# Attention stage of a fused cross-attention and mixture-of-experts kernel: split first loads, values projected batch by batch, scores taken one step ahead

## The chip, the cores and the metric

One core of a Trainium2 chip. The metric is the device time of one execution in microseconds (us); lower is better. All inputs lie in HBM when the kernel starts.

## What is computed

The input x has 4 batches of 1024 tokens with 256 values each, in fp32. Cut to what matters, the reference is:

```python
x = x + cross_attention(layernorm(x), ctx, mask)   # 16 heads of 16, 77 context rows of 192, softmax over 77
x = x + ffn(layernorm(x))

def cross_attention(x, context, mask):
    q = x @ Wq; k = context @ Wk; v = context @ Wv             # split into 16 heads
    scores = where(mask, q k^T / 4, -max)
    return (softmax(scores) @ v) @ Wo

def ffn(x):                                                      # 1024 wide
    out = down_s(silu(gate_s(x)) * up_s(x))                      # shared expert, all tokens
    # 7 routed experts, the two best by softmax(x @ router), weighted
    return out + sum_e combine[:, e] * expert_e(x)
```

## The kernel before, in words

The 4096 tokens are 32 tiles of 128. **Phase A** (attention, both layernorms, the router's logits) runs over these tiles as a software pipeline. Then come 16 blocks of 256 tokens for the shared expert, then the routed experts, 256 gathered tokens at a time. The feed-forward matmuls split each fp32 operand into a high and a low part (lines 637 and 623). They are the larger part of the kernel, and the change does not touch them.

Each engine runs its own hand-written program, and semaphores join them. In phase A every program is a sequence of **steps**. Step i calls `step(s, has, tile)` with s = i mod 4. `has(o)` says whether tile i + o exists, `tile(o)` is its number, and each engine's program names the stages in a fixed order. There is no planner: the order within a step is the order of the code, and each engine takes its instructions strictly in that order.

The stages of one tile n are spread over the steps as follows.

- Step n-2: VectorE takes the statistics of x (`norm_stats`, L872 and L875), and GpSimd makes the deviation of them (`deviation`, L378 to L383).
- Step n-1: ScalarE normalises x (L688, seen as L681), TensorE transposes it (L520), ScalarE copies it to `both_T` (L706, seen as L678), TensorE makes the query (`query`, L514), VectorE copies it to `qT` (L923).
- Step n: TensorE makes the scores twice. `score` (L483) has tokens on the partitions, and VectorE takes the maximum of each head from it (`maximum`, L881 to L886). `score_T` (L491) has context rows on the partitions. The maxima are transposed (L568) and copied by ScalarE to `top_T` (L700), and `subtract_top` (L498) takes them off inside PSUM. Then ScalarE makes four exponentials into `probT` (L710).
- Step n+1: `attend` (L507) multiplies with the values, ScalarE copies the result to `o_s` (L697), TensorE transposes it back (L572), VectorE divides by the sums into `att` (L913).
- Step n+2: `att` is transposed (L520), copied, and multiplied with Wo (L598).
- Step n+3: VectorE adds x (L896) and takes the statistics of the sum, and GpSimd makes its deviation.
- Step n+4: ScalarE normalises it, TensorE transposes it and makes the router's logits (L589). SyncE stores the rows, the transposed rows and the sum.

TensorE's order within step i of before is: `score` and `score_T` of tile i; `attend` of i-1; the transposes of `att` (i-2), of the normalised x (i+1) and of the normalised sum (i-4); the transpose of the maxima of i; the four back transposes of i-1; `subtract_top` of i; the query of i+1; the router of i-4; Wo of i-2. ScalarE's order is: normalise x (i+1), normalise the sum (i-4), `o_s` (i-1), `top_T` (i), `both_T`, four exponentials of i. One copy to `both_T` takes the transposed rows of two tiles, i+1 and i-4.

PSUM banks 0 to 3 (G0 and on) hold the scores, later the attention output and the transposes. Banks 4 to 7 (S0 and on) hold the transposed scores, and in parts the results of Wo and of the router, which is why the router waits for the second exponential of the step (line 585):

```python
if has(-LX):
    pe.wait_ge(ac_rows, tile(0) + 2)
    if has(0):
        pe.wait_ge(ac_exp, 4 * tile(0) + 2)
```

**The start.** SyncE's queue loads all constants in one transfer (L290), the token numbers, four x tiles (L293), and pads. ScalarE's queue loads the context with both projections (Wk and Wv) in one transfer, then the mask twice (L675). TensorE waits for all three of these, projects the keys of all batches (L466), then the values of all four batches (L471), and only then begins step -1. VectorE makes constants (L828 to L832), the mask's helpers and the keys (`key_values`, L838 to L861), and lays out the values (L865, L867). `raw`, in which the context lay, is then loaded with the shared expert's weights (L300), and GpSimd splits them into high and low parts, one piece a step (L402, L404).

**The end of phase A.** The last steps have fewer stages. SyncE waits for the stores of the tiles, loads the first transposed block, and the shared expert begins (L637).

## Time and profile before

| | before |
|---|---|
| median of 3 runs | 1235.01 us |
| lowest and highest run | 1230.3 and 1235.88 us |
| the profiled execution's own time | 1236.33 us |
| its span, first to last instruction | 1234.1 us |
| mean granted TensorE clock, share of 2.4 GHz | 0.984 |
| instructions | 29970 |

The three runs differ by 5.6 us. Phase A takes about 287 us of the span, and the feed-forward part the rest. PE is TensorE's matmuls and PEld its weight loads, DVE is VectorE, ACT is ScalarE, POOL is GpSimd, SP is SyncE. L-numbers are lines of the kernel. A line can be that of a helper: all of ScalarE's copies stand under L678 and its normalisations under L681.

### The profile page before, as it was taken

The numbers are of one execution on the slowest core, as the hardware profiler recorded it, in microseconds if no ns is written. First come the engines' busy times: TensorE is split into PE (matmuls) and PEld (weight loads), VectorE is DVE, ScalarE is ACT, GpSimd is POOL, SyncE is SP. The second block draws the span as 40 slices with busy tenths as digits, with TensorE's granted clock in tenths as the row PEclk, the third lists the DMA queues.
The fourth block names the chain that finished last, engine by engine and source line by source line (L and its number), as shares of the span: only waits on it lengthen the run. The fifth ranks groups of instructions, "written<-read, shape, count | busy, mean of one in ns | idle before, by whom it ended". The sixth has DMA issues, their size and how long they took to land.

```text
span 1234.1 us, 29970 instructions
## 1 busy us (share of the span) xinstructions
PE 1182.3 (96%) x11595; PEld 1124.2 (91%) x11596; DVE 590.5 (48%) x1297; ACT 455.2 (37%) x809; POOL 360.2 (29%) x473
## 2 busy tenths in 40 slices
PE   6999999987999999999999999999999999999995
PEld 3777878767999999999999999999999999999995
DVE  4566666643743333336335545534435435443432
ACT  0466656643522233224223333422324324332231
POOL 1233444330077600002322322322332232233222
PEclk9999999987999999999999999999999999999998
DMA  4232323224252211113311414141213221121121
GB/s 159 76 97 88 92 87 90 87 72 150 65 142 52 36 41 51 51 43 95 76 22 29 137 22 132 30 128 30 34 31 119 38 34 20 31 34 30 22 33 17
DMA packets 66296, 80.98 MB, mean 66 GB/s; under 512 B 18088, under 2 KB 60584, under 8 KB 65192
## 3 DMA queue, kind: packets, MB, share of 16 engines
q1 hardware_dynamic: 48832, 41.13, 11.4%
q0 software_dynamic: 16160, 19.22, 9.7%
q10 hardware_dynamic: 1240, 19.75, 4.1%
q8 instruction: 44, 0.72, 0.3%
q14 instruction: 20, 0.16, 0.1%
HBM read 53.26 MB, written 27.03 MB: 65 GB/s over the span
## 4 chain that ended last, share of the span: by engine, by line
PE 90%; issue 3%; DMA 3%; ACT 2%; DVE 1%; POOL 0%; POOLq 0%; ACTq 0%; SPq 0%; DVEq 0%
PE ps L637 47%; PE ps L623 24%; PE ps L491 3%; PE ps L507 3%; PE ps L598 2%; PE ps L520 2%; PE ps L483 2%; PE ps L589 1%; ACT arena L710 1%; PE ps L609 1%; PE ps L572 1%; DMA out_rows<-arena,rows_s 1%; PE ps L498 1%; PE ps L471 1%; DMA mask_k<-in_mask_t 1%
## 5 line engine op out<-in xcount | busy, mean ns | idle before, releaser
L637 PE MATMUL ps<-xT_hi,w_hi 128*128 128x256 f32 x1664 | 472.7, 284 | 0.6 <-DVE arena L954 0.6
L637 PE MATMUL ps<-xT_lo,w_hi 128*128 128x256 f32 x1664 | 472.4, 284 | 0.0
L637 PE MATMUL ps<-xT_hi,w_lo 128*128 128x256 f32 x1664 | 472.3, 284 | 0.0
L739 ACT ACTIVATE arena<-ps 128x512 f32<-128x512 f32 x208 | 124.1, 597 | 539.5 <-PE ps L637 537.7
L637 PEld LDWEIGHTS ps<-xT_hi,w_hi 128*128 128x128 f32 x1664 | 321.0, 193 | 0.8 <-DVE arena L954 0.8
L637 PEld LDWEIGHTS ps<-xT_lo,w_hi 128*128 128x128 f32 x1664 | 321.0, 193 | 0.0
L637 PEld LDWEIGHTS ps<-xT_hi,w_lo 128*128 128x128 f32 x1664 | 320.9, 193 | 0.0
L954 DVE TENSOR_TENSOR arena<-arena,ps 128x512 f32<-128x512 f32 x208 | 142.9, 687 | 337.2 <-PE ps L637 334.8
L426 POOL DMA_INDIRECT out_rows<-arena,rows_s x74 | 121.8, 1646 | 432.4 <-DVE rows_s L977 387.3
L623 PE MATMUL ps<-w_hi,hid_hi 128*128 128x256 f32 x832 | 240.0, 288 | 0.2 <-issue 0.2
L623 PE MATMUL ps<-w_lo,hid_hi 128*128 128x256 f32 x832 | 236.8, 285 | 0.0
L623 PE MATMUL ps<-w_hi,hid_lo 128*128 128x256 f32 x832 | 236.7, 285 | 0.0
L623 PEld LDWEIGHTS ps<-w_hi,hid_hi 128*128 128x128 f32 x832 | 161.0, 194 | 0.6 <-issue 0.6
L623 PEld LDWEIGHTS ps<-w_hi,hid_lo 128*128 128x128 f32 x832 | 161.0, 193 | 0.0
L623 PEld LDWEIGHTS ps<-w_lo,hid_hi 128*128 128x128 f32 x832 | 160.9, 193 | 0.0
L678 ACT ACTIVATE hid_hi<-arena 128x512 fp32r<-128x512 f32 x208 | 130.1, 625 | 60.9 <-DVE arena L954 60.9
L948 DVE TENSOR_TENSOR hid_lo<-arena,hid_hi 128x512 fp32r<-128x512 f32 x208 | 142.8, 687 | 5.1
L440 POOL DMA_INDIRECT arena<-xn_d,slots_g x72 | 74.2, 1030 | 173.0 <-DMA slots_g<-table_d 141.5
L416 POOL DMA_INDIRECT table_d<-pay,pos x64 | 66.3, 1036 | 81.6 <-DVE routes L1053 62.4
L976 DVE TENSOR_SCALAR arena<-ps,slots_m 128x256 f32<-128x256 f32 x72 | 31.5, 480 | 109.7 <-PE ps L623 100.9
L710 ACT ACTIVATE arena<-ps 77x512 f32<-77x512 f32 x128 | 65.4, 590 | 7.3 <-PE ps L498 3.8
L378 POOL TENSOR_SCALAR mv<-mv 128x1 f32<-128x1 f32 x64 | 14.2, 222 | 160.2 <-DVE mv L875 157.7
(134 smaller groups left out, 1103.0 us busy)
## 6 DMA issues: line engine op xcount, KB each, us to landing
raw<-in_experts ACTq DMA_DIRECT2D x6, 3072.0 KB, 10.5
arena<-in_x SPq DMA_DIRECT2D x64, 128.0 KB, 2.9
raw<-in_experts SPq DMA_DIRECT2D x2, 3072.0 KB, 9.9
x_d<-x SPq DMA_DIRECT2D x32, 128.0 KB, 3.7
xn_d<-xn SPq DMA_DIRECT2D x32, 128.0 KB, 3.0
xT_d<-both_T SPq DMA_DIRECT2D x32, 128.0 KB, 2.1
arena<-xT_d SPq DMA_DIRECT2D x16, 256.0 KB, 2.9
arena<-x_d SPq DMA_DIRECT2D x16, 256.0 KB, 2.9
```

The source lines that it names most:

```text
L416: po.indirect_dma_start(out=table_d, out_offset=bass.IndirectOffsetOnAxis(ap=pos[:, k, t:t + 1], axis=0), in_=pay[:, k, t, :], in_offset=N ...
L426: po.indirect_dma_start(out=out, out_offset=bass.IndirectOffsetOnAxis(ap=rows_s[:, t:t + 1], axis=0), in_=y[:, t, :], in_offset=None, comp ...
L440: po.indirect_dma_start(out=xin[:, t, :], out_offset=None, in_=xn2_d, in_offset=bass.IndirectOffsetOnAxis(ap=slots_g[:, t, 0:1], axis=0)). ...
L491: mm(ps[0:M, S0 + j, cut(q * P, P)], keys[row_group(j), batch, q // 2, cut(q % 2 * M, M)], qT[row_group(j), cut(q // 2 * P, P)], start=q = ...
L507: i = mm(ps[row_group(c), G0, cut(n * P, P)], vals[0:M, batch, 4 * n + c, :], probT[0:M, j, cut((2 * half + e) * P, P)], start=True, stop= ...
L623: i = mm(ps[:, Y_BANK + t, 0:D], a[:, f, cut(t * P, P)], w[par][:, cut(o, D)], start=f == 0 and n == 0, stop=f == FT - 1 and n == 2)
L637: i = mm(ps[:, bank, cut(f * BLK, BLK)], w[par][:, cut(o, P)], a[:, k, :], start=k == 0 and n == 0, stop=k == KT - 1 and n == 2)
L678: return nc.scalar.activation(dst, src, ACT.Copy)
L710: nc.scalar.activation(probT[0:M, j, :], ps[0:M, S0 + j, :], ACT.Exp, scale=HD ** -0.5).then_inc(ac_exp, 1)
L739: nc.scalar.activation(gate[:, p % 2, :], ps[:, GATE + p % 2, :], ACT.Silu).then_inc(b_silu[p], 1)
L948: V.tensor_tensor(hid_lo[:, pair, :], hid[:, pair, :], hid_hi[:, pair, :].bitcast(F32), ALU.subtract).then_inc(b_hlo[p], 1)
L954: V.tensor_tensor(hid[:, cut(2 * p, 2), :].rearrange("p f n -> p (f n)"), gate[:, p % 2, :], ps[:, UP + p % 2, :], ALU.mult).then_inc(b_h[ ...
```

## The change

- The first loads are split and put in another order. SyncE's queue: x tile 0; the first 640 constant columns (identity and Wq); x tile 1; the other constants; x tiles 2 and 3; the token numbers. ScalarE's queue: the mask twice, Wk, the context, Wv, as five transfers. The context and Wv now lie in `routes`, Wk in `raw`.
- TensorE projects the keys, then begins with step -2. The values are projected one batch at a time: batch 0 behind the query of tile 0 (step -2), batches 1 to 3 at the ends of steps 0 to 2. VectorE lays them out likewise.
- The statistics, the deviation, the normalisation, the query, `score` and the maximum of a tile are all made one step earlier than before. `score_T`, `subtract_top` and the exponentials stay in step n. `qT` and `probT` have two slots each for this. `top_T` and `minus` move into the memory of `hid_lo`.
- TensorE's order in step i is now: `score` of i+1; `score_T` of i; `subtract_top` of i; `attend` of i-1; the transposes of `att` (i-2), of x (i+2), of the sum (i-4) and of the maxima (i+1); the back transposes of i-1; the router of i-4; the query of i+2; Wo of i-2; in steps 0 to 2 the values of one batch.
- ScalarE's order is now: normalise x (i+2), normalise the sum (i-4), exponentials 0 and 1 of i, `o_s` (i-1), `both_T`, `top_T` (i+1), exponentials 2 and 3 of i.
- GpSimd makes the deviation of x (tile i+3) before that of the sum (tile i-3).
- SyncE loads the shared expert's weights once the keys are made, no longer also once the values are projected.

The core of the diff:

```diff
@@ SyncE
-            sp.dma_start(consts_s[:], consts).then_inc(ld_const, 16)
+            load_x(0)
+            sp.dma_start(consts_s[:, 0:FIRST_CONSTS], consts[:, 0:FIRST_CONSTS]).then_inc(ld_query, 16)
+            load_x(1)
+            sp.dma_start(consts_s[:, FIRST_CONSTS:], consts[:, FIRST_CONSTS:]).then_inc(ld_const, 16)
+            load_x(2)
+            load_x(3)
             sp.dma_start(token_s[:], token_no).then_inc(ld_const, 16)
-            for i in range(UNROLL):
-                sp.dma_start(xa[:, i, :], x[cut(i * P, P), :]).then_inc(ld_xa[i], 16)
...
-            sp.wait_ge(pe_vals, 1)
             sp.wait_ge(dv_keys, 1)
             sp.dma_start(raw[:], experts[0]).then_inc(ld_raw0, 16)
@@ GpSimd
             def step(s, has, tile):
+                if has(3):
+                    po.wait_ge(dv_ag1, tile(3) + 1)
+                    apart(po)
+                    deviation(mv1[:, (s + 1) % 2, :], po_eps1, po_pow1, po_dev1, tile(3) + 1)
                 if has(-3):
...
-                if has(2):
-                    po.wait_ge(dv_ag1, tile(2) + 1)
@@ TensorE
-            pe.wait_ge(ld_ctx, 16 * CTX_LOADS)
+            pe.wait_ge(ld_keys, 32)
...
+            def project_values(b):
                 for k, kp in ((0, P), (1, DC - P)):
-                    last = mm(ps[0:M, S0 + b, 0:D], ctx_s[0:kp, k, cut(b * M, M)], wkv_s[0:kp, 1, k, :],
+                    last = mm(ps[0:M, S0 + 2, 0:D], ctx_s[0:kp, k, cut(b * M, M)], wv_s[0:kp, k, :],
                               start=k == 0, stop=k == 1)
...
-                    score(batch(0))
+                    score(batch(1), (s + 1) % 2)
+                if has(0):
...
-                    score_T(batch(0))
+                    score_T(batch(0), s % 2)
+                    pe.wait_ge(ac_top, tile(0) + 1)
+                    subtract_top()
                 if has(-1):
...
                     i.then_inc(pe_back, 1)
-                if has(0):
-                    pe.wait_ge(ac_top, tile(0) + 1)
-                    if tile(0) == 0:
-                        pe.wait_ge(dv_minus, 1)
-                    subtract_top()
-                if has(1):
-                    pe.wait_ge(ac_rows, tile(1) + 1)
-                    query(s % 2)
                 if has(-LX):
-                    pe.wait_ge(ac_rows, tile(0) + 2)
+                    pe.wait_ge(ac_rows, tile(0) + 3)
                     if has(0):
                         pe.wait_ge(ac_exp, 4 * tile(0) + 2)
...
                     last.then_inc(pe_r, 1)
+                if has(2):
+                    pe.wait_ge(ac_rows, tile(2) + 1)
+                    if has(1):
+                        pe.wait_ge(ac_top, tile(1) + 1)
+                    query(s % 2)
+                    if tile(2) == 0:
+                        pe.wait_ge(ld_values, 16)
+                        project_values(0)
                 if has(-2):
...
+                if has(1) and 0 < tile(1) < B:
+                    pe.wait_ge(ac_exp, 4 * tile(0) + 3)
+                    project_values(tile(1))
@@ ScalarE
-            for dst, src in ((raw[:, cut(0, 2 * B * M + 4 * D)], ctx_w),
-                             (mask_s[:], mask.rearrange("b k -> (b k)").unsqueeze(0).partition_broadcast(P)),
+            for dst, src in ((mask_s[:], mask.rearrange("b k -> (b k)").unsqueeze(0).partition_broadcast(P)),
                              (mask_k[0:M, :], mask_t)):
-                ac.dma_start(dst, src).then_inc(ld_ctx, 16)
+                ac.dma_start(dst, src).then_inc(ld_mask, 16)
+            ac.dma_start(raw[:, cut(0, 2 * D)], ctx_w[:, cut(2 * B * M, 2 * D)]).then_inc(ld_keys, 16)
+            ac.dma_start(context[:, 0:2 * B * M], ctx_w[:, 0:2 * B * M]).then_inc(ld_keys, 16)
+            ac.dma_start(context[:, 2 * B * M:], ctx_w[:, KEY_COLS:]).then_inc(ld_values, 16)
...
+                if has(0):
+                    ac.wait_ge(pe_st, tile(0) + 1)
+                    soften(0, s % 2)
+                    soften(1, s % 2)
                 if has(-1):
                     ac.wait_ge(pe_o, tile(-1) + 1)
                     copy(o_s[:].rearrange("p n t -> p (n t)"), ps[:, G0, :]).then_inc(ac_o, 1)
-                if has(0):
-                    ac.wait_ge(pe_top, tile(0) + 1)
-                    copy(top_T[:], ps[:, G0 + 3, 0:P]).then_inc(ac_top, 1)
...
                     copy(both_T[s % 2][:, part, :], ps[:, G0 + 2, :].rearrange("p (k n) -> p k n", n=P)[:, part, :]).then_inc(ac_rows, 1)
+                if has(1):
+                    ac.wait_ge(pe_top, tile(1) + 1)
+                    copy(top_T, ps[:, G0 + 3, 0:P]).then_inc(ac_top, 1)
                 if has(0):
-                    ac.wait_ge(pe_st, tile(0) + 1)
-                    for j in range(RG):
-                        nc.scalar.activation(probT[0:M, j, :], ps[0:M, S0 + j, :], ACT.Exp, scale=HD ** -0.5).then_inc(ac_exp, 1)
+                    soften(2, s % 2)
+                    soften(3, s % 2)
@@ VectorE
-                if has(0):
-                    maximum(tile(0) + 1)
+                if has(1):
+                    maximum(tile(1) + 1)
...
-                if has(1) and not has(0):
+                if has(2) and not has(1):
+                    constants()
                     key_values()
-                if has(1):
-                    dv.wait_ge(pe_qp, tile(1) + 1)
-                    V.tensor_copy(qT[:], ps[:, G0 + 3, cut(P, D)]).then_inc(dv_qt, 1)
+                if has(2):
+                    dv.wait_ge(pe_qp, tile(2) + 1)
+                    V.tensor_copy(qT[:, s % 2, :], ps[:, G0 + 3, cut(P, D)]).then_inc(dv_qt, 1)
+                if has(2) and tile(2) == 0:
+                    lay_values(0)
+                if has(1) and 0 < tile(1) < B:
+                    lay_values(tile(1))
...
+            key_masks()
+            phase_a(dv, step, -3, TILES + LX - 2)
```

## Rows read from the trace of the kernel before

**Rows 1.** The page, part 1: engine busy (share of the span) x instructions.

```profile
PE 1182.3 (96%) x11595; PEld 1124.2 (91%) x11596; DVE 590.5 (48%) x1297; ACT 455.2 (37%) x809; POOL 360.2 (29%) x473
```

**Rows 2.** Timeline, one step of phase A: start us, us, engine, line, operation [idle before].

```profile
124.99 0.81 PE L483 MATMUL ps<-keys,qT 32*128 32x154 f32 x16
...
125.72 1.11 PE L491 MATMUL ps<-qT,keys 32*77 32x128 f32 x32
...
126.76 1.08 PE L507 MATMUL ps<-arena,vals 77*32 77x128 f32 x32
...
127.78 0.44 PE L520 MATMUL ps<-consts_s,att 128*128 128x128 f32 x2
127.91 0.60 ACT L678 ACTIVATE arena<-ps 128x512 f32<-128x512 f32 x1 [0.58 <-PE ps L507]
...
128.27 0.38 PE L520 MATMUL ps<-consts_s,xn 128*128 128x128 f32 x2
...
128.59 0.62 PE L572 MATMUL ps<-consts_s,arena 128*128 128x128 f32 x4
128.79 0.28 ACT L678 ACTIVATE top_T<-ps 128x128 fp32r<-128x128 f32 x1 [0.28 <-PE ps L568]
128.97 0.59 ACT L678 ACTIVATE both_T<-ps 128x512 f32<-128x512 f32 x1
...
129.15 0.50 PE L498 MATMUL ps<-top_T,minus 32*77 32x128 f32 x16
...
129.61 1.16 PE L514 MATMUL ps<-both_T,consts_s 128*128 128x128 f32 x8
129.70 2.04 ACT L710 ACTIVATE arena<-ps 77x512 f32<-77x512 f32 x4
...
130.92 0.58 PE L589 MATMUL ps<-consts_s,both_T 128*128 128x7 f32 x4
...
131.36 1.11 PE L598 MATMUL ps<-consts_s,attT 128*128 128x256 f32 x4
...
132.40 0.81 PE L483 MATMUL ps<-keys,qT 32*128 32x154 f32 x16
```

**Rows 3.** Waits, 60 to 200 us: us in total, times, longest us.

```profile
ACT arena L681 <- POOL mv L383: 36.3, 19, 2.0
```

**Rows 4.** DMA issues, 0 to 30 us: KB each, us to landing.

```profile
consts_s<-in_consts SPq DMA_DIRECT2D x1, 665.5 KB, 6.2
```

**Rows 5.** Timeline, the start of phase A.

```profile
10.14 5.37 PE L466 MATMUL ps<-raw 128*128 128x308 f32 x8 [10.14 <-DMA mask_k<-in_mask_t]
...
15.44 8.58 PE L471 MATMUL ps<-raw 128*77 128x256 f32 x16
...
19.23 0.99 DVE L859 TENSOR_SCALAR keys<-raw,parity 128x616 f32<-128x616 f32 x2
...
24.68 0.38 ACT L678 ACTIVATE both_T<-ps 128x256 f32<-128x256 f32 x1 [11.03 <-PE ps L520]
...
25.11 2.07 PE L514 MATMUL ps<-both_T,consts_s 128*128 128x128 f32 x8 [0.47 <-ACT both_T L678]
...
27.70 1.41 PE L483 MATMUL ps<-keys,qT 32*128 32x154 f32 x16 [0.52 <-DVE qT L923]
...
35.43 1.41 PE L483 MATMUL ps<-keys,qT 32*128 32x154 f32 x16 [0.52 <-DVE qT L923]
```

**Rows 6.** Timeline of TensorE, the scores of steps 2, 3 and 31, and step 32.

```profile
45.11 0.81 PE L483 MATMUL ps<-keys,qT 32*128 32x154 f32 x16 [0.52 <-DVE qT L923]
...
51.49 0.81 PE L483 MATMUL ps<-keys,qT 32*128 32x154 f32 x16
...
258.34 0.81 PE L483 MATMUL ps<-keys,qT 32*128 32x154 f32 x16
...
264.27 0.58 PE L589 MATMUL ps<-consts_s,both_T 128*128 128x7 f32 x4 [1.27 <-ACT arena L710]
...
265.74 1.81 PE L507 MATMUL ps<-arena,vals 77*32 77x128 f32 x32
```

More of the change, by code:

```diff
@@ L134, in program @@
         top = sb("top", [P, RG, RGP], F32R)
-        top_T = sb("top_T", [P, P], F32R)
-        minus = sb("minus", [P, 4, M], F32R)
         pick = sb("pick", [P, 4])
@@ L500, in subtract_top, with attend @@
                 i.then_inc(pe_st, 1)
-            def attend(batch):
+            def attend(batch, slot):
                 for n in range(4):
@@ L507, in attend @@
                         i = mm(ps[row_group(c), G0, cut(n * P, P)], vals[0:M, batch, 4 * n + c, :],
-                               probT[0:M, j, cut((2 * half + e) * P, P)], start=True, stop=True)
+                               probT[slot][0:M, j, cut((2 * half + e) * P, P)], start=True, stop=True)
                 i.then_inc(pe_o, 1)
```

170 lines of the change are left out of this document (94 added, 76 removed).

## The prediction

> **What bounds the kernel now.** I read the page's engine table first: TensorE is busy for 96% of the span and the next engine for 48% [rows 1]. So only three things can gain: TensorE work taken away, TensorE made to wait less, or TensorE started sooner. The change takes no matmul away, so I read phase A for waits. In the timeline of one step [rows 2] the reader should subtract the start of one group of matmuls from the start of the next. From score to score the step takes 132.40 - 124.99 = 7.41 us, made of score 0.73, score_T 1.04, attend 1.02, the seven transposes up to L572 0.81, back transposes 0.56, subtract_top 0.46, query 1.31, router 0.44 and Wo 1.04.
>
> Two of these are longer than their work. The query is 8 matmul instructions of 128 columns. Its group lasts 1.16 to the end of its last result, and one result comes about 0.2 to 0.3 after the place where a next group may begin (L520 with x is 0.38 long, while TensorE advances by 0.81 / 7 = 0.12 for each of the seven transposes from 127.78 on). That leaves about 0.97 of work, yet the router starts 1.31 after it. What it waits for is the second exponential: L710 starts at 129.70, four take 2.04, so two are done at about 130.8, and the router starts at 130.92. So this wait is worth 1.31 - 0.97 = 0.34 us. The back transposes need 4 x 0.11 = 0.44 and take 0.56: subtract_top stands behind `top_T`, which ends at 129.07. That is worth 0.12. Together 0.46 us a step are lost, and the rest is TensorE's own pace.
>
> The start is a chain of another kind. TensorE first works at 10.14, when the mask's transfer has landed, projects keys for 5.3 us and values for 8.6, and the first scores start at 27.70 [rows 5]. The same score group takes 1.41 at 35.43 and 0.81 at 45.11 [rows 5, 6]. So the clock goes from 1.2 to 2.4 GHz between them, in a stretch in which TensorE has no gap. Waits around `qT` (0.52 each [rows 5]) stand before that stretch.
>
> **The start, step by step.** *First transfers.* Before, constants of 665.5 KB that shared the engines with the context's transfer landed 6.2 us after their issue [rows 4]. Now TensorE needs about 600 KB from ScalarE's queue (mask, Wk, context), issued up to some 2 us later. I take 7.0 us for its start, bounds 5.5 and 10.1 (no gain at all). The Trainium skill speaks against splitting: "DMA: Bandwidth & Descriptors", Bandwidth, gives 341 GB/s for a transfer of 1 MB and 138 for 64 KB, and advises 1 MiB and more. By an estimate from that page the pieces would make the start some 1.3 us later than my 7.0 and the sum smaller by as much. No row here shows split loads.
>
> *Keys and first query.* Keys take until 7.0 + 5.3 = 12.3. VectorE's chain from there to `keys` took 20.22 - 15.44 = 4.8 [rows 5], so the keys are there at 17.1. Then comes `qT` (0.45). Meanwhile TensorE makes the query (2.07) and the values of batch 0 (8.58 / 4 = 2.15), to about 17.7. The first score is at 17.7, ten us sooner than before. But score 0 to score 1 is the same chain through maximum, transposes, query and `qT` that took 7.73 before (27.70 to 35.43), less about 0.7 for the subtraction that stood ahead of the query. So step 0 starts at 17.7 + 7.0 = 24.7.
>
> *Steps 0 to 2.* Step 0 holds the groups of the old step 0, plus the values of batch 1 (2.15), which hide the wait for `qT` (0.5): 24.7 + 7.73 + 2.15 - 0.5 = 34.1. The old step 1 took 45.11 - 35.43 = 9.68. With batch 2's values and the hidden wait that is 11.3, or 45.4 at the end, if the clock rises where it rose before. But TensorE now has no gap from the query of step 0 (about 30.3) on, five us earlier than before (35.43). I take the clock to rise some 3 us sooner, which gives back about half of that and more of the values' time: step 2 starts at 43.7 (bounds 42 and 46). Step 2 takes the old 6.38 [rows 6] plus about one Wo (1.04) for the last values. So step 3 starts at 51.1 against 51.49: **-0.4**, bounds -2.2 and +5. The seven us saved before the first score go into projecting the values at the slow clock inside the steps and into the chain of step -1.
>
> **A full step after.** The pace by rows 2 is score 0.73, score_T 1.04, subtract_top 0.46 (its `top_T` is a step old), attend 1.02: 3.25. Seven transposes 0.81: 4.06. Back transposes 0.44: 4.50. Then router 0.44, query 0.97, Wo 1.04: 6.95 with no wait. What is late next is `both_T`, now right behind the back transposes instead of behind the subtraction too. The last pair of the x and sum transposes starts near 3.73 and lasts 0.38, to about 4.11, the copy takes 0.59 [rows 2], the hand-over 0.05 (24.68 + 0.38 to 25.11 [rows 5]): the router can start at 3.73 + 0.38 + 0.04 + 0.59 + 0.05 = 4.79 and waits 0.29. So the step is 6.95 + 0.29 = **7.2 us instead of 7.4**. The bounds are 6.9 (wait gone) and 7.4 (nothing gained). I take 7.2, since each number is a row at this clock.
>
> ScalarE holds it: exponentials 0 and 1 run from 2.3 to 3.3, `o_s` can start at attend's end plus 0.1 (before: 126.76 to 127.91), so 3.35 to 3.95, before the back transposes want it at 4.06. Its total is unchanged, below 5 us in 7.2. `top_T` ends near 5.0, ahead of the query at 5.2. `qT` is ready near 6.9. The cover before was router and Wo, and is now Wo alone, with 0.2 left. Whoever loses that cover pays at the next score.
>
> There are 26 such steps (4 to 29): the old ones are (258.34 - 51.49) / 28 on average [rows 6]. Gain 26 x 0.2 = **-5.2** (bounds 0 and -13). Step 3 has no router: **-0.1**.
>
> **The end.** Of the old last two full steps (14.8) the score and query of tiles that no longer exist go earlier. Step 30 has no query and no x transposes, and step 31 no score, though score_T still waits for x1. The old step 31 waited 1.27 us for exponentials [rows 6]. I get 5.96 each, bounded by attend, `o_s`, back transposes: 11.9, **-2.9** (bounds -2 and -4). After 265.74 the same chain remains: cost 0. There the clock had just fallen (attend takes 1.81 against 1.08 [rows 2, 6]), and whether it falls again is worth 1.5 either way.
>
> **Costed at nothing.** GpSimd's order: ScalarE waits for it 36.3 us in 19 steps [rows 3], none of it on TensorE's path. Deviation of x first makes that of the sum later by one deviation, which I bound by the longest wait, 2.0 us. Behind ScalarE's wait stand now exponentials 0 and 1, and TensorE's subtraction does not end before 2.2 into the step, which covers it. SyncE: x reloads move a step with their use. The shared weights are issued at 17 instead of 24 and used at step 1, so never waited for. The two slots are memory only.
>
> **Sum.** -0.4 - 0.1 - 5.2 - 2.9 = -8.6. On the profiled execution's 1236.33 that is 1227.7. The median of the runs lies 1.3 lower, 1235.01, and I predict against it: **1226.4 us**.
>
> **The rivals.**
> - *The router does not wait:* `both_T` is in time, or other hand-overs shrink. Step 6.95, so another 26 x 0.27 = 7 us: 1219.4. For: 0.46 is lost now. Against: the row durations add up to 4.79. Chance 0.18.
> - *The wait only changes its name:* router for `both_T` and score for `qT` take the full 0.46, the step stays 7.41. Then start and end remain, -3.4: 1231.6. For: only 0.2 cover is left at `qT`. Chance 0.20.
> - *The split start brings nothing:* the mask's small transfers land at 10.1 as before, and three us go from the sum: 1229.5. For: the mask landed last before [rows 5]. Against: it is now ahead of all other transfers of its queue. Chance 0.10.
> - *Slower:* ScalarE's queue. Its normalisation of the sum waits for GpSimd up to 2.0 us [rows 3], GpSimd now makes that value second, and the first exponentials are queued behind. From the point where this normalisation ends past the subtraction (2.2 into the step), `o_s` and the back transposes slip by as much. A slip of 0.6 over the old step is 26 x 0.6 - 3.4 = +12: 1247. For: the order. Against: ScalarE's last exponential now ends near 6 of the step, so both normalisations can start a step's end earlier. Chance 0.06.
>
> **How the numbers follow.** The forecast has 0.46. A difference of 0.5% (6.2 us) is about what a measurement of this kernel can tell from none: faster means below 1228.8. The forecast's own range is 1222 to 1230, and about four fifths of it lie below that line. Faster: 0.37 + 0.18 + 0.04 of the split start + 0.03 = 0.62. Slower 0.06, same 0.32. The range takes in the missing wait and the renamed wait: 1218 to 1232.
>
> **What the changed profile would show.** A score-to-score distance of 7.2 in steps 4 to 29, no gap between query and the next group, and TensorE's idle before L589's successor ended by ScalarE's `both_T`, near 0.3. First keys matmul near 7, first score near 18, score of step 0 near 25, score of step 2 of 0.8 us near 44. Gate matmuls starting near 278.5 instead of 287.1. The forecast is wrong if the step is 7.4 or more, or if the wait moves to `qT`.

## The result, and the profile after

The changed kernel takes **1216.07 us** (median of 4 runs, 1215.51 to 1216.37), and the kernel before 1232.65 beside it (4 runs, 1230.27 to 1235.88). The ratio is 0.9863, with a 95% interval of 0.9834 to 0.9893, so it is faster by 1.4%. The forecast was 1226.4 with a range of 1218 to 1232. The sign was right. The size was wrong, and the time lies below the range. The forecast was made against 1235.01, the median of the three runs it could see. Against 1232.65 the change gains 16.6 us, where 8.6 was forecast. The profiled execution took 1216.09 us, its span 1214.3.

The page's engine table of the kernel after stands first, as in [rows 1].

```profile
PE 1162.0 (96%) x11595; PEld 1115.4 (92%) x11596; DVE 587.0 (48%) x1297; ACT 457.0 (38%) x810; POOL 359.4 (30%) x473
```

TensorE runs the same 11595 matmuls in 20.3 us less, at an unchanged share of the span. The busy time thus fell by as much as the span. It can't tell work from waiting here: consecutive groups overlap, and a wait shorter than this overlap leaves no gap in the busy time (`wo_first` below shows one of 0.1 us). Where the time went is read by subtracting starts of TensorE's groups, as the prediction did. The first column is the trace behind [rows 1 to 6], the second a later trace of the same kernel before (experiment `before_again`), the third the kernel after.

| stretch, us | before | before, again | after | after - before | forecast |
|---|---|---|---|---|---|
| start to the score of step 3 | 51.49 | 46.46 | 48.31 | -3.2 | -0.4 |
| step 3 | 6.55 | 6.56 | 6.78 | +0.2 | -0.1 |
| 26 full steps (one) | 192.9 (7.42) | 192.9 (7.42) | 182.5 (7.02) | -10.4 | -5.2 |
| steps 30 and 31 | 14.8 | 15.0 | 11.5 | -3.3 | -2.9 |
| step 32 to the first gate matmul | 21.4 | 19.7 | 20.6 | -0.8 | 0 |
| from there to the span's end | 947.0 | 945.3 | 944.6 | -2.4 | 0 |
| span | 1234.1 | 1225.9 | 1214.3 | -19.8 | -8.6 |

Steps 3 to 29 are the same in both traces of before. The start is not, and that has to be kept out of the reading: the second trace is 5.0 us ahead at step 3, 0.25 of it because the loads landed sooner and 4.8 by the clock, as `before_again` shows. The stretches behind step 31 differ too, by 3.3 us together, so the -3.2 of the change there is no more than two traces of one kernel differ by.

**A full step.** The timeline of one step of the kernel after, with what [rows 2] shows of before; columns are start, duration, engine, line, operation, and the idle time before it with its releaser.

```profile
104.24 0.81 PE L495 MATMUL ps<-keys,qT 32*128 32x154 f32 x16
...
104.85 0.60 ACT L708 ACTIVATE xn<-x,mv 128x256 f32<-128x256 f32 x1 [0.83 <-POOL mv L393]
...
104.97 1.06 PE L503 MATMUL ps<-qT,keys 32*77 32x128 f32 x29
...
105.80 0.30 PE L510 MATMUL ps<-hid_lo 32*77 32x128 f32 x1
105.80 0.28 PE L503 MATMUL ps<-qT,keys 32*77 32x128 f32 x3
105.83 0.52 PE L510 MATMUL ps<-hid_lo 32*77 32x128 f32 x15
...
106.28 1.08 PE L519 MATMUL ps<-arena,vals 77*32 77x128 f32 x32
106.39 1.08 ACT L711 ACTIVATE probT<-ps 77x512 f32<-77x512 f32 x2 [0.94 <-PE ps L510]
...
107.29 0.44 PE L532 MATMUL ps<-consts_s,att 128*128 128x128 f32 x2
...
108.11 0.62 PE L590 MATMUL ps<-consts_s,arena 128*128 128x128 f32 x4
108.20 0.60 ACT L705 ACTIVATE both_T<-ps 128x512 f32<-128x512 f32 x1 [0.18 <-PE ps L532]
...
108.85 0.61 PE L601 MATMUL ps<-consts_s,both_T 128*128 128x7 f32 x4
...
109.32 1.14 PE L526 MATMUL ps<-both_T,consts_s 128*128 128x128 f32 x8
...
110.29 1.03 PE L620 MATMUL ps<-consts_s,attT 128*128 128x256 f32 x4
...
111.25 0.81 PE L495 MATMUL ps<-keys,qT 32*128 32x154 f32 x16
```

The reader is to subtract again. From score to score it is 111.25 - 104.24 = 7.01, made as follows, with the experiment that came out best beside it:

| start to next start, us | before [rows 2] | forecast | after | `wo_first` |
|---|---|---|---|---|
| score | 0.73 | 0.73 | 0.73 | 0.63 |
| score_T | 1.04 | 1.04 | 0.86 | 0.79 |
| subtract_top | 0.46 | 0.46 | 0.45 | 0.47 |
| attend | 1.02 | 1.02 | 1.01 | 1.01 |
| seven transposes | 0.81 | 0.81 | 0.82 | 0.82 |
| back transposes (and wait) | 0.56 | 0.44 + 0.29 | 0.74 | 0.46 |
| router | 0.44 | 0.44 | 0.47 | 0.68 |
| query (and wait) | 1.31 | 0.97 | 0.97 | 0.89 |
| Wo | 1.04 | 1.04 | 0.96 | 0.86 |
| step | 7.41 | 7.24 | 7.01 | 6.61 |

The query no longer has the 0.34 behind it, and the router now waits 0.30 for `both_T`, whose copy ends at 108.80: both as forecast. But score_T costs 0.18 less and Wo 0.08 less than in [rows 2], and the forecast had taken both over unchanged. The rows also show that score_T and subtract_top overlap: the last three matmuls of score_T (x3) start at 105.80, at the same time as the first of subtract_top.

**The start.** TensorE's timeline of the kernel after, for [rows 5, 6].

```profile
9.64 5.36 PE L476 MATMUL ps<-routes,raw 128*128 128x308 f32 x8 [9.64 <-DMA routes<-in_ctx_w]
...
17.96 2.12 PE L482 MATMUL ps<-routes 128*77 128x256 f32 x4
20.01 1.41 PE L495 MATMUL ps<-keys,qT 32*128 32x154 f32 x16
...
27.09 1.41 PE L495 MATMUL ps<-keys,qT 32*128 32x154 f32 x16 [0.52 <-DVE qT L964]
...
34.48 0.81 PE L495 MATMUL ps<-keys,qT 32*128 32x154 f32 x16
...
40.93 0.81 PE L495 MATMUL ps<-keys,qT 32*128 32x154 f32 x16
```

The keys start at 9.64 instead of the forecast 7.0, so everything up to the first two scores is 2.3 late (20.0 and 27.1 against 17.7 and 24.7). Then the clock rises, near 32 us, where the first trace of before had it only near 44. That brings step 1 to 34.5, where 34.1 was forecast, and step 2 to 40.9 instead of 43.7. Two errors met and the second was the larger. Why the keys were late shows in the profile's DMA line of the first 12 us (40 slices of 0.3 us, busy share of the 16 engines in tenths, and GB/s):

```profile
DMA  0000008923120003899999999999999994994100
GB/s 0 0 0 0 0 17 133 144 60 77 52 36 18 11 9 92 313 384 360 400 408 423 410 412 403 395 403 398 396 409 376 475 573 176 355 338 137 34 20 0
```

From 2.4 to 4.5 us the engines are almost idle, and then they move about 400 GB/s. The two transfers of the mask now stand at the head of ScalarE's queue, and `mask_third` below shows that the gap is theirs.

**The end.** TensorE's timeline of the last steps; 249.07 is the start of step 32, 265.74 before [rows 6].

```profile
237.56 0.81 PE L495 MATMUL ps<-keys,qT 32*128 32x154 f32 x16
...
249.07 1.08 PE L519 MATMUL ps<-probT,vals 77*32 77x128 f32 x32
...
269.67 0.56 PE L662 MATMUL ps<-xT_hi,w_hi 128*128 128x256 f32 x1
```

**ScalarE's wait.** The waits of the kernel after, 60 to 200 us (us in total, times, longest), for [rows 3]:

```profile
ACT xn L708 <- POOL mv L393: 17.0, 20, 1.2
...
ACT arena L708 <- POOL mv L393: 10.4, 20, 0.5
```

The wait of the normalisations for GpSimd is shared out to two instructions and shorter together. In the step above the second one ends at 105.45, and the exponentials queued behind it start at 106.39, when TensorE's subtraction lets them. So this queue isn't on TensorE's path here. Whether GpSimd's order has a part in that, the forecast hadn't asked the trace; an experiment does.

### The profile page after: what moved, and what is told of

Read it like the earlier page. It is cut to its first block, busy times and chain, and to the rows that moved or that the text cites. A ratio compares the mean times of both kernels' runs of the same rounds, so it can differ in the third digit from the quotient of the medians.

```text
span 1214.3 us, 30005 instructions
## 1 busy us (share of the span) xinstructions
PE 1162.0 (96%) x11595; PEld 1115.4 (92%) x11596; DVE 587.0 (48%) x1297; ACT 457.0 (38%) x810; POOL 359.4 (30%) x473
## 4 chain that ended last, share of the span: by engine, by line
PE 90%; DMA 3%; ACT 2%; issue 2%; DVE 1%; POOL 1%; SPq 0%; POOLq 0%; ACTq 0%; DVEq 0%
PE ps L662 48%; PE ps L648 24%; PE ps L526 3%; PE ps L503 3%; PE ps L519 2%; PE ps L620 2%; PE ps L532 2%; PE ps L495 2%; PE ps L601 1%; ACT both_T L705 1%; PE ps L634 1%; DMA out_rows<-arena,rows_s 1%; PE ps L510 1%; DMA routes<-in_ctx_w 1%; PE ps L476 0%
## 5 line engine op out<-in xcount | busy, mean ns | idle before, releaser
L921 DVE TENSOR_REDUCE smax<-ps 128x4 f32<-128x308 f32 x128 | 52.2, 470 | 9.3 <-PE ps L495 9.3
```

What stands on the lines that cost most here:

```text
L921: V.tensor_reduce(smax[:, j, :], ps[:, G0 + j, 0:4 * M].rearrange("p (q k) -> p q k", k=M), AX.X, ALU.max).then_inc(dv_max, 1)
```

## The experiments

There are twelve experiments, in three groups. Each group shares a chip and its runs of the kernel before (medians 1232.58, 1230.41 and 1232.71). The second group (`loads_old_order`, `mask_third`, `values_first`, `warm_start`) ran on another chip than the other two, and its runs of before are 2 us lower. So its times are best compared by their ratios, and its traces by the starts in them. Unless a diff says otherwise, an experiment is the changed kernel with the edit shown.

### before_again and after_again: the two kernels, unedited

> The kernel before, unchanged, profiled once more, to see what of the start and of the end is fixed by the code. If the time at which TensorE's clock rises is fixed by the code, the 0.81 us score group comes again at 45.1 and the gate matmuls start at 287.1. If it is not (the four runs shown fall in two pairs, 1230.3 and 1235.9), the rise comes at another time, and the span is up to 6 us shorter. The full step must be 7.41 us in either case.

> The changed kernel, unchanged, profiled once more. The full step must be 7.02 us again. The clock rose at 32 us in the first trace; if that is the code's doing it rises there again, if it is chance it rises elsewhere, and the time moves by up to 5 us. Ratio to before 0.985 to 0.988 if the first result was typical.

The kernel before took 1228.01 in its one run, which is just below the fastest of the 11 runs beside it (1228.3 to 1238.12, median 1232.58). The kernel after took 1215.77 (0.9859, interval 0.9831 to 0.9886) and its step is 7.02 again, so the result repeats. In the profile of `after_again` step 3 starts at 47.53 instead of 48.31: the score of step -1 runs at the high clock (0.83 at 19.94, against 1.41 at 20.01) and that of step 0 at the low one again (1.41 at 26.31). TensorE's timeline of `before_again`:

```profile
33.99 0.81 PE L483 MATMUL ps<-keys,qT 32*128 32x154 f32 x16 [0.52 <-DVE qT L923]
34.62 1.05 PE L491 MATMUL ps<-qT,keys 32*77 32x128 f32 x32
...
46.46 0.81 PE L483 MATMUL ps<-keys,qT 32*128 32x154 f32 x16
```

The score of step 1 takes 0.81 at 33.99, where the same instructions took 1.41 at 35.43 in [rows 5]. The order of work is the same, and so is the gap before it (0.52). So the code alone doesn't fix where the clock rises from 1.2 to 2.4 GHz: by the durations it rose near 32 us here (the query at 32.31 takes 1.16) and near 44 there (the query at 42.89 takes 1.70). The profile's granted clock reads 1.00 in both stretches, so at the start of these two traces only the durations show the level. Step 3 starts 4.8 us sooner for it, with nothing changed. Against this trace the change loses 1.9 us up to step 3 and 0.2 in step 3, gains 10.4 in the full steps and 3.5 in the last two, and loses 0.2 behind them: 11.6 in all. The rest of the 16.6 between the medians I read as the clock's timing in the runs of before, whose times spread over 10 us (1228.3 to 1238.12) where those of after spread over 2.2. The mean granted clock of the runs of before goes the same way, but loosely: of the 21 in the third group the fastest (1226.95) has 0.989, and the four slowest (1238.29 to 1239.15) have 0.981 to 0.985. Only the profiled runs show their starts, so this part is argued and not shown.

### copy_split: `both_T` copied in two, the router's half first

```diff
-                    copy(both_T[s % 2][:, part, :], ...).then_inc(ac_rows, 1)
+                if has(-LX):
...
+                    copy(both_T[s % 2][:, KT:2 * KT, :], ...).then_inc(ac_rows2, 1)
+                if has(2):
+                    copy(both_T[s % 2][:, 0:KT, :], ...).then_inc(ac_rows, 1)
```

> The copy of the transposed rows in two, that of the sum first, so that the router waits for 0.38 us of copy instead of 0.59, and the query for the other. Theory (the copy ends last ahead of the router, 0.30 us a step): the idle before the router falls to about 0.1, a like one of about 0.1 appears before the query, the step is 6.9 us and the time 3 us (26 x 0.12) below the changed kernel. Rival (ScalarE's queue as a whole sets the step): one more copy lengthens it, the step is 7.1 or more.

It took 1212.6 us (0.9829, 0.9801 to 0.9856), 3.2 below `after_again`, and the step is 6.87 instead of 7.02. From the back transposes to the router it is 0.53 instead of 0.74, and the router itself costs 0.06 more. That confirms that the router's wait is for the length of this copy and that it is on the path.

### wo_first: Wo and query ahead of the router

```diff
-                if has(-LX):
-                    pe.wait_ge(ac_rows, tile(0) + 3)
...
-                    last.then_inc(pe_r, 1)
+                if has(-2):
+                    pe.wait_ge(dv_ont, tile(-2) + 1)
...
+                    last.then_inc(pe_wo, 1)
...
+                if has(-LX):
+                    pe.wait_ge(ac_rows, tile(0) + 3)
...
+                    last.then_inc(pe_r, 1)
```

> Wo, then the query, then the router, instead of router, query, Wo. Wo needs nothing of the copy, so it hides the 0.30 us wait. The router (0.47) is then all that covers the copy of the query to its buffer (about 0.65 after the query's end). Theory (what counts is what stands between a group and its copy): no idle before Wo, about 0.2 before the next score, step 6.9 us, 2 to 4 us below the changed kernel. Rival (the wait was hidden anyway, or moves whole): step 7.0.

It took **1205.59 us** (0.9774, 0.9747 to 0.9802), 10.2 below `after_again` where I had expected 2 to 4. Its step, in TensorE's timeline (L601 is Wo here and L620 the router):

```profile
107.47 0.81 PE L495 MATMUL ps<-keys,qT 32*128 32x154 f32 x16 [0.17 <-DVE qT L964]
108.10 1.06 PE L503 MATMUL ps<-qT,keys 32*77 32x128 f32 x32
...
111.19 0.62 PE L590 MATMUL ps<-consts_s,arena 128*128 128x128 f32 x4
111.65 1.03 PE L601 MATMUL ps<-consts_s,attT 128*128 128x256 f32 x4
112.51 1.05 PE L526 MATMUL ps<-both_T,consts_s 128*128 128x128 f32 x8
113.40 0.51 PE L620 MATMUL ps<-consts_s,both_T 128*128 128x7 f32 x4
114.08 0.81 PE L495 MATMUL ps<-keys,qT 32*128 32x154 f32 x16 [0.17 <-DVE qT L964]
```

114.08 - 107.47 = 6.61 against 7.02, and 26 x 0.41 = 10.7 us accounts for the whole gain. By the table above 0.28 comes from the back transposes: Wo, whose `attT` has long been there, covers the copy. Another 0.17 comes from score and score_T. score_T may not start before VectorE's x1, which frees Wo's bank. In the kernel after x1 runs from 104.44 to 104.86 and score_T starts at 104.97, 0.73 after score. Here x1 starts 0.05 into the step instead of 0.20, and score takes 0.63. `before_again` has the same 0.63 in step 1 (33.99 to 34.62), where no x1 exists yet, and [rows 2] has 0.73. So score_T waited 0.1 us in every full step of both kernels, without an idle gap in the profile, since score's last matmul was still under way. Wo and query cost 0.18 less, which I can't assign to a wait. The router gives 0.21 back, where its 0.47 hides less of `qT`'s copy.

### loads_old_order, mask_third: what the transfers are worth

```diff
# loads_old_order
-            load_x(0)
-            sp.dma_start(consts_s[:, 0:FIRST_CONSTS], consts[:, 0:FIRST_CONSTS]).then_inc(ld_query, 16)
-            load_x(1)
-            sp.dma_start(consts_s[:, FIRST_CONSTS:], consts[:, FIRST_CONSTS:]).then_inc(ld_const, 16)
...
+            sp.dma_start(consts_s[:], consts).then_inc(ld_query, 16)
...
+            pe.wait_ge(ld_values, 16)
+            pe.wait_ge(ld_mask, 32)
# mask_third: both mask transfers moved behind Wk and the context
+            ac.dma_start(raw[:, cut(0, 2 * D)], ctx_w[:, cut(2 * B * M, 2 * D)]).then_inc(ld_keys, 16)
+            ac.dma_start(context[:, 0:2 * B * M], ctx_w[:, 0:2 * B * M]).then_inc(ld_keys, 16)
             for dst, src in ((mask_s[:], ...), (mask_k[0:M, :], mask_t)):
```

> The changed kernel with the first transfers as before: constants whole and first, x after them, Wk, context and Wv ahead of the mask, and TensorE waiting for all of them. Everything else as changed. Theory of the prediction (the split starts TensorE 3 us sooner): first keys matmul about 3 us later than the 9.64 of the changed kernel. What its trace suggests instead (9.64 against 10.14: the split gave 0.5): first keys matmul at 10 to 10.5, the first score 0.5 to 1 us later than 20.0, and a time within 1.5 us of the changed kernel. The full step stays 7.02.

> The changed kernel with the two mask transfers behind Wk and the context on their queue. In the changed trace the DMA engines were almost idle from 2.2 to 4.5 us, with the mask's small transfers at the head of ScalarE's queue. Theory (the mask's transfer holds up what is queued behind it): Wk and the context land about 2 us sooner, first keys matmul at 7.0 to 8.0, VectorE's mask work and statistics later, but the keys sooner; step 0 starts 1 to 2 us sooner. Rival (the idle stretch is the queues' own start-up): first keys matmul at 9.5.

With the constants whole, the mask last in its queue and TensorE waiting for all of it, the time is 1217.17 us (0.9883, 0.9847 to 0.9919). The keys start at 10.13 and the first score at 20.54, against 9.6 and 20.0. So the change's new order of transfers, with TensorE's shorter list of waits, is worth 0.5 us at the start. At step 3 nothing of it is left to see (48.09 against 48.31 and 47.53), and in the time it lies inside the intervals. This run changes three things at once (constants whole, mask last, more to wait for), so it puts no price on the splitting alone.

`mask_third` took 1213.42 us (0.9853, 0.9817 to 0.9889). Its TensorE timeline, and its DMA line of the first 12 us:

```profile
6.09 5.36 PE L476 MATMUL ps<-routes,raw 128*128 128x308 f32 x8 [6.09 <-DMA routes<-in_ctx_w]
14.55 0.66 PE L532 MATMUL ps<-consts_s,arena 128*128 128x128 f32 x2 [3.10 <-ACT arena L708]
```

```profile
DMA  0000009348999999984221356689999999843210
```

The keys start 3.5 us sooner, at 6.09, and the engines are busy from 3.0 us on instead of from 4.8. The stretch of low rates has moved with the mask: it now lies at 5.4 to 7.2 us. So it was the mask ahead of them that held them up. But then TensorE waits 3.10 us for the first normalised tile, because VectorE takes its work in order, and its work on the mask, which now lands later, stands there ahead of the first tile's statistics. The first score comes at 18.99, one us sooner, not 3.5.

The prediction weighed a rule here. The Trainium skill, "DMA: Bandwidth & Descriptors", Bandwidth, has small transfers far below large ones, measured there on transfers that GpSimd issues. Here pieces of 128 to 345 KB in two queues move about 400 GB/s together, so for several transfers of this size at once the trace doesn't agree. For the mask, 38.5 KB spread to 128 partitions, the sign of the rule is right.

### values_first: all values projected before step -1

```diff
-                    last = mm(ps[0:M, S0 + 2, 0:D], ...
+                    last = mm(ps[0:M, S0 + b, 0:D], ...
...
-                        project_values(0)
+                        for b in range(B):
+                            project_values(b)
...
-                if has(1) and 0 < tile(1) < B:
-                    pe.wait_ge(ac_exp, 4 * tile(0) + 3)
-                    project_values(tile(1))
```

> The changed kernel with the values of all four batches projected in step -2, right behind the first query, none later. Theory (what moves the work is only the clock at which it runs): the first score comes 3 x 2.1 = 6 us later if the clock is low there, less what hid behind VectorE's keys; steps 0 to 2 are 1.1 us shorter each; step 3 starts 1 to 4 us later than 48.3. Rival (the projections in the steps are what delays step 3): step 3 starts at 48 or sooner. The dense stretch may also raise the clock sooner, which would show in the length of the score group.

It took 1218.95 us (0.9898, 0.9862 to 0.9935). The first score is at 23.20 instead of 20.0 and step 3 at 50.21 instead of 48.31, and the gate matmuls start 1.8 us later. So spreading the values over steps 0 to 2 goes with a gain of about 2 us in the traces, and of 3 to 5 by the medians and ratios. It is less than the 3.2 at the first score, because what moves into the steps is paid there. Not all of it is the spreading's: here the clock is low once more at step 1 (its score takes 1.41 at 36.59), and that step takes 7.41, where `before_again` with the same groups at the high clock takes 6.10 (33.99 to 40.09). That is 1.3 of the 1.9 us at step 3.

### warm_start: thirteen matmuls of zeros before the keys

```diff
+            pe.wait_ge(dv_zero, 1)
+            for _ in range(13):
+                mm(ps[:, S0 + 3, 0:D], zero[:, 0:P], zero[:], start=True, stop=True)
```

> The changed kernel with 13 matmuls of zeros (128 x 128 by 256 columns) on TensorE ahead of the keys, into a bank that is written later; they use no input, and end near 8 to 10 us. Theory (the start is paid at half clock: 5.4 for the keys, 2.1 for the query, 2.1 for the values, 1.4 for each score): the clock is up when the keys begin, they take about 2.9 us, and step 0 starts 2 to 4 us sooner; the full step stays 7.02. Rival (the chain there is VectorE's and the loads'): under 1 us.

It took 1213.56 us (0.9857, 0.9819 to 0.9894). TensorE's timeline (the score is L498 here):

```profile
1.24 8.87 PE L475 MATMUL ps<-zero 128*128 128x256 f32 x26 [1.24 <-DVE zero L861]
9.95 2.82 PE L479 MATMUL ps<-routes,raw 128*128 128x308 f32 x8
...
17.73 1.41 PE L498 MATMUL ps<-keys,qT 32*128 32x154 f32 x16 [1.94 <-DVE qT L967]
```

The keys take 2.82 instead of 5.36, so matmuls of zeros do bring the high clock. Yet the first score is only 2.3 sooner, and again at the low clock, because TensorE has nothing to do between 15.8 and 17.7: VectorE's chain to `keys` and `qT` sets that start, as the forecast had it.

### sum_dev_first: GpSimd's order as before the change

```diff
-                if has(3):
-                    po.wait_ge(dv_ag1, tile(3) + 1)
-                    apart(po)
-                    deviation(mv1[:, (s + 1) % 2, :], po_eps1, po_pow1, po_dev1, tile(3) + 1)
                 if has(-3):
...
+                if has(3):
+                    po.wait_ge(dv_ag1, tile(3) + 1)
+                    apart(po)
+                    deviation(mv1[:, (s + 1) % 2, :], po_eps1, po_pow1, po_dev1, tile(3) + 1)
```

> The changed kernel with GpSimd's order as before: the deviation of the sum (tile i-3) ahead of that of x (tile i+3). Theory (neither is waited for by TensorE, at a distance of a step): full step 7.02, time within 1 us of the changed kernel. Rival (making x's deviation first is part of the gain, since ScalarE normalises x first): full step 7.1 or more, 3 us slower or more.

It took **1233.6 us** (1.0009, 0.9982 to 1.0035): this one exchange takes the whole gain away. The step is 7.67, longer than before the change. Its timeline, one step:

```profile
108.96 0.22 POOL L388 TENSOR_SCALAR mv<-mv 128x1 f32<-128x1 f32 x1 [3.90 <-DVE mv L915]
...
109.56 0.81 PE L495 MATMUL ps<-keys,qT 32*128 32x154 f32 x16
...
111.47 0.26 POOL L393 TENSOR_SCALAR mv<-mv 128x1 f32<-128x1 f32 x1 [0.21 <-POOL mv L390]
...
111.76 0.60 ACT L708 ACTIVATE arena<-arena,mv 128x256 f32<-128x256 f32 x1 [3.53 <-POOL mv L393]
...
112.76 1.05 ACT L711 ACTIVATE probT<-ps 77x512 f32<-77x512 f32 x2
...
113.72 0.58 ACT L705 ACTIVATE arena<-ps 128x512 f32<-128x512 f32 x1
...
114.35 0.66 PE L590 MATMUL ps<-consts_s,arena 128*128 128x128 f32 x4 [0.76 <-ACT arena L705]
```

Read it from the bottom. TensorE's back transposes wait 0.76 for `o_s`, which ScalarE copies at 113.72, behind two exponentials, which stand behind two normalisations, the first of which waited 3.53 for x's deviation. GpSimd makes that deviation second, at 111.47. It waited 3.90 for the sum's statistics, which are the last of VectorE's step (ready at 108.75), while x's had lain ready since 106.51. With x first, GpSimd does x in that time, and both normalisations are over 1.2 us into the next step, before the subtraction ends.

### subtract_late: score and maximum ahead, `subtract_top` where it was

```diff
-                    pe.wait_ge(ac_top, tile(0) + 1)
-                    subtract_top()
...
+                if has(0):
+                    pe.wait_ge(ac_top, tile(0) + 1)
+                    subtract_top(s % 2)
...
+                    ac.wait_ge(pe_st, tile(0) + 1)
+                    for j in range(RG):
+                        soften(j, s % 2)
```

Query and router also stand in the order of before, and `top_T` has two slots.

> The changed kernel with the scores and the maximum still a step ahead, but subtract_top back behind the back transposes, then query, router, Wo, and all four exponentials at the end of ScalarE's step, as before. Theory (the gain of the full step is subtract_top's new place: it follows score_T, which uses the array in the same four row groups, and frees the router of the exponentials; taking the maximum sooner only makes that possible): the step goes back to 7.3, of the old 7.41 only the 0.1 wait for the copied maxima is won, score_T takes 1.04 again instead of 0.86, and the query to the router 1.3 instead of 0.97; some 7 us slower than the changed kernel. Rival (the earlier maximum alone brings the gain): step 7.1 or less.

It took **1235.88 us** (1.0028, 1.0006 to 1.005), with a step of 7.41, that of before. TensorE's timeline (L588 is the back transposes, L610 the router):

```profile
108.14 1.11 PE L503 MATMUL ps<-qT,keys 32*77 32x128 f32 x32
109.19 1.08 PE L519 MATMUL ps<-arena,vals 77*32 77x128 f32 x32
...
111.02 0.62 PE L588 MATMUL ps<-consts_s,arena 128*128 128x128 f32 x4
111.57 0.50 PE L510 MATMUL ps<-hid_lo 32*77 32x128 f32 x16
112.02 1.14 PE L526 MATMUL ps<-both_T,consts_s 128*128 128x128 f32 x8
...
113.34 0.58 PE L610 MATMUL ps<-consts_s,both_T 128*128 128x7 f32 x4 [0.19 <-ACT probT L712]
```

So making the maximum a step sooner gains nothing by itself. What gains is what it allows: the subtraction right behind score_T, and with it the first two exponentials ahead of the router. The edit takes all of this back together, so the parts are told only by the distances. score_T has its 1.05 back, now that attend follows. The router waits for the second exponential again. And the back transposes still take 0.55, although `top_T` is a step old and can't be waited for. The 0.12 that the prediction had called a wait for it is not one.

### three_moves, three_moves_warm: the best pieces together

```diff
# three_moves: wo_first and mask_third, and the first tile's statistics ahead of VectorE's work on the mask
+            phase_a(dv, step, -3, -3)
...
-            phase_a(dv, step, -3, TILES + LX - 2)
+            phase_a(dv, step, -2, TILES + LX - 2)
# three_moves_warm: also zeros before the keys, and again near the end of phase A
+            for _ in range(6):
+                mm(ps[:, S0 + 3, 0:D], zero[:, 0:P], zero[:], start=True, stop=True)
...
+            for _ in range(7):
+                mm(ps[:, S0 + 3, 0:D], zero[:, 0:P], zero[:], start=True, stop=True)
```

> Wo first then query then router (6.61 us a step, 10 us below the changed kernel, both measured), the mask's transfers behind Wk and the context (first keys matmul at 6.1, measured), and VectorE's statistics of tile 0 ahead of its work on the mask. The last was what TensorE waited for when the mask came third (3.1 us idle before the first transposes). Theory: keys at 6.1, first transposes right behind them at 11.5, the first score near 18, step 3 near 45.5 and a time near 1203. Rival (the mask's helpers gate the keys as well, so nothing is won): first score at 19, 1205.

> three_moves with matmuls of zeros in two idle stretches of TensorE: 6 ahead of the keys and 7 ahead of the last step of phase A, where it waits some 5 us for stores and loads. They use no input. Theory (a busy TensorE is given 2.4 GHz): keys and query partly at the full clock, and the first gate matmuls too, which took about 4.5 us at half clock before; together 1 to 3 us below three_moves. Rival (they fill idle time at half clock and are still running when the work comes): the same or up to 1 us slower.

They took 1205.12 us (0.9782, 0.9753 to 0.981) and 1203.6 us (0.9772, 0.9738 to 0.9807). Both are within the interval of `wo_first`. In `three_moves` the keys start at 5.67 and the first score at 17.84, 2.2 sooner than in the kernel after. Yet step 2 starts at 40.19, only 0.7 sooner, and later than in `mask_third` (39.08). Its scores of steps -1 and 0 both take 1.41, where the first of them takes 0.81 in `mask_third`, and the query at 30.23 still takes 2.05. So the low clock took the rest. In `three_moves_warm` the zeros near the end have the clock at 2.4 GHz when the gate matmuls start, at 255.1, where it comes back 3 to 6 us later in the other traces. By an estimate from those, half of that time should be saved. The trace doesn't show it: from the gate matmuls to the end it takes 945.1 us, and `three_moves` takes 944.2. What it wins lies ahead of them (255.1 against 259.1). The medians differ by 1.5, with intervals that overlap, so neither set of zeros is shown to pay. **The version to keep is `wo_first`**: one exchange on top of the change, 2.3% below the kernel before.

## Why the prediction was wrong in size

Its steps, one by one.

- **Query to router, 0.34 a step: right.** The query takes 0.97 in the kernel after.
- **The wait that takes its place, 0.29 for `both_T`: right.** It is 0.30, and `copy_split` moves it.
- **TensorE's own pace, 6.95 a step: this is the step that failed.** It is 6.71. score_T was taken over from [rows 2] at 1.04, with attend behind it. In its new place it costs 0.86. `subtract_late` shows that the neighbour makes the difference: 1.05 with attend behind it and 0.86 with the subtraction. Wo was taken at 1.04, with the router ahead of it, and is 0.96 with the query ahead of it. The trace of before had this price, in step 2, where there is no router: 51.49 - 50.53 = 0.96.

```profile
50.53 1.03 PE L598 MATMUL ps<-consts_s,attT 128*128 128x256 f32 x4
51.49 0.81 PE L483 MATMUL ps<-keys,qT 32*128 32x154 f32 x16
```

Together it is 0.26 a step less, 0.02 of it given back in small differences, so the step is 0.4 shorter than before instead of 0.2. Over 26 steps that is 5.2 us of the 10.3 us between forecast and median. (The forecast's own sum, 7.24 against 7.41, gave 0.17, rounded to 0.2; unrounded it is 4.4 us and not 5.2, and the miss is 6.0.) I had used start-to-start distances as if they belonged to the group alone. They depend on its neighbours: score_T's on what follows, Wo's on what stands ahead.

- **The baseline: 2.4 of the 10.3.** The forecast took 8.6 from 1235.01, and the kernel before has 1232.65 beside the result.
- **The 0.12 at the back transposes: right sum, wrong reason.** The forecast called it a wait for `top_T`. `subtract_late` has 0.55 without that wait, and `wo_first` has 0.46 with Wo behind the back transposes. So this price too goes with what follows, and not with a wait. I read it as the price of a change from one kind of matmul to another, which no run shows further.
- **The start, -0.4: -3.2 in the shown traces.** The keys' start was forecast at 7.0 and was 9.64: the mask at the head of the queue held up what came behind it, and `mask_third` with 6.09 shows that 7.0 was enough for these transfers without the mask ahead of them. The chain from the keys to the first score, 10.7 by the forecast, was 10.4. Then the clock rose near 32 us, sooner than I took. In the first trace of before it had risen near 44, in `before_again` near 32. So 4.8 us of the baseline's start were not the kernel's. Against `before_again` the start is 1.9 slower, or 1.1 by `after_again`, so the new start is not shown to gain anything. I had no second trace of before, but I could have put this spread into the range: the three runs shown went from 1230.3 to 1235.88.
- **Step 3, -0.1: it was +0.2.** score_T has an idle wait of 0.34 for VectorE's x1 there, which the forecast left out.
- **The end, -2.9: right** (-3.3, inside -2 to -4). The stretch behind it, costed at zero, moved by 0.8, less than the 1.6 between the two traces of before.
- **From the gate matmuls on, costed at nothing:** -2.4 against the first trace, -0.6 against `before_again`. The work there is the same. The high clock comes back 6.0 us after the first gate matmul in the one and 4.6 us after it in the kernel after. By an estimate from these that is worth half of the 1.4 us; the rest isn't assigned.
- **GpSimd's order, "costed at nothing": right for the forecast's total, wrong as a statement about the edit.** The forecast's argument was that TensorE's subtraction covers ScalarE's wait. With GpSimd's order of before it doesn't, and the step is 0.65 longer, 17 us in all. The row was there: 36.3 us of waiting in 19 steps [rows 3]. I asked only whether it was on the path before the change, and not whether the exponentials, now queued behind it, would be.

**The rivals.** "The router does not wait" gave 1219.4 and comes nearest, but its mechanism is wrong: the router waits, and the work is cheaper. "The wait only changes its name" is out (7.01, not 7.41). "The split start brings nothing" is nearly true, 0.5 us, but the time it gave (1229.5) was far off. The slower rival had the right place with the wrong sign for this edit: ScalarE's queue behind GpSimd does decide, at 0.65 us a step, in the order that the change had removed. It took the second value to be the late one because it comes second. What makes it late is whether its input lies ready while GpSimd waits for the other's.

**What stays open.** Why score_T followed by the subtraction takes 0.18 less than followed by attend isn't shown, beyond the overlap of its last matmuls with the subtraction's first. Nor is it shown why Wo costs less behind the query than behind the router. The 0.18 that Wo and query save in `wo_first` isn't assigned. How much of the 16.6 us is the code's is known only to lie near 11.6, by one pair of traces. And I can't say what lets the clock rise some 12 us sooner in one execution of the same code than in another.

## What to carry to other kernels

Cost a group of matmuls together with its neighbours: the same instructions took 0.86 or 1.05 us by what followed, and 0.96 or 1.04 by what stood ahead. When work is queued behind a waiting instruction on an in-order engine, ask of every engine above it in the chain whether it serves first what is ready first; here that order, on GpSimd, with ScalarE between it and TensorE, was worth as much as the whole change. And before putting a few microseconds of a start down to a change, look at two executions of the same kernel.

## What the hardware showed unexpectedly

- TensorE's clock, as the durations show it, rose from 1.2 to 2.4 GHz near 44 us in one execution of the kernel before and near 32 us in another, which was worth 4.8 us at step 3. Two executions of the kernel after differ as well: the first score took 1.41 in one and 0.83 in the other. With TensorE working without a gap for longer, over zeros (`warm_start`), it was high in the keys (2.82 us instead of 5.36), and low again at the first score, behind a gap of 1.94 us.
- Two mask transfers of together 39 KB at the head of a queue left the 16 DMA engines nearly idle for 2.1 us (2.4 to 4.5) and put off the transfers behind them: keys at 9.64 instead of 6.09. Placed third, they had their stretch of low rates at 5.4 to 7.2 us instead.
- Pieces of 128 to 345.5 KB, several of them under way in two queues, moved about 400 GB/s together (5.1 to 9.0 us of the kernel after).
